# Squares and sums of the delta rule's output taken chunk by chunk, and one logarithm and exponential for all four sets

## The edit

The squares and the sums move into the chunk loop. Behind chunk `c`'s copies ACT squares that chunk of all four sets (4 x 128 = 512 columns) into one of two small buffers, and waits beforehand for its own copies and, from the third chunk on, for the sum of chunk `c - 2`. DVE sums chunk `c - 1` behind `state_out(c)` and `value_rows(c + 2)`; the last two sums stand behind the loop. The epsilon, logarithm, exponential and refinement are then done once, on 4 x 136 = 544 columns. The four multiplications of the rows stay one for each set, and follow each other on DVE. The tiles `osum`, `oy` and `ot` have another place, which overlaps `x2`; so POOL's copy into `x2` now also waits for the last of those multiplications. The transposes, the copies to `oT` and all that follows have the same text as before.

```diff
+        UOc = cut(R3, [NS, NC, P])
-        sqo = cut(41264, [NC, HG, HD])
-        osum = cut(43440, [NC * HG])
-        oy = cut(43576, [NC * HG])
-        ot = cut(43712, [NC * HG])
+        sqo = [cut(43520 + 512 * n, [NS, HG, HD]) for n in range(2)]
+        osum = cut(TAIL + 3072, [NS, NC, HG])
+        oy = cut(TAIL + 3616, [NS, NC, HG])
+        ot = cut(TAIL + 1024, [NS, NC, HG])
...
             pool.wait_ge(a_done, 2 * NC)
+            pool.wait_ge(on_ready, NS)
             st.link(nc.gpsimd.tensor_copy(x2[:, :, C], token2[:, :]))
...
-
+                act.wait_ge(u_ready, 2 * c + 2)
+                if c >= 2:
+                    act.wait_ge(osum_ready, c - 1)
+                nc.scalar.activation(sqo[c % 2].rearrange("p s h d -> p s (h d)"), UOc[:, :, c, :], ACT.Square
+                                     ).then_inc(osq_ready, 1)
+
+            act.wait_ge(ov_ready, 1)
+            nc.scalar.activation(oy, osum, ACT.Ln).then_inc(act_step, 1)
+            act.wait_ge(act_step, 4)
+            nc.scalar.activation(oy, oy, ACT.Exp, scale=-0.5).then_inc(ov_near, 1)
             for s in range(NS):
-                act.wait_ge(u_ready, 2 * NC)
-                if s:
-                    act.wait_ge(osum_ready, s)
-                nc.scalar.activation(sqo.rearrange("p c h d -> p (c h d)"), UO[s].rearrange("p c x -> p (c x)"),
-                                     ACT.Square).then_inc(osq_ready, 1)
-                act.wait_ge(ov_ready, s + 1)
-                nc.scalar.activation(oy, osum, ACT.Ln).then_inc(act_step, 1)
-                act.wait_ge(act_step, s + 4)
-                nc.scalar.activation(oy, oy, ACT.Exp, scale=-0.5).then_inc(ov_near, 1)
                 for k in range(5 * s, 5 * s + 5):
...
+            def squares_summed(c):
+
+                dve.wait_ge(osq_ready, c + 1)
+                V.tensor_reduce(osum[:, :, c, :], sqo[c % 2], AX, ALU.add).then_inc(osum_ready, 1)
+
             for c in range(NC - 1):
                 state_out(c)
                 if c + 2 < NC:
                     value_rows(c + 2)
-
+                if c:
+                    squares_summed(c - 1)
+            squares_summed(NC - 2)
+            squares_summed(NC - 1)
+
+            flat = [a.rearrange("p s c h -> p (s c h)") for a in (osum, oy, ot)]
+            dve.wait_ge(osum_ready, NC)
+            V.scalar_tensor_tensor(out=flat[0], in0=flat[0], scalar=1.0 / HD, in1=epsq[:, :], op0=ALU.mult, op1=ALU.add
+                                   ).then_inc(ov_ready, 1)
+            dve.wait_ge(ov_near, 1)
+            st.link(V.tensor_tensor(flat[2], flat[1], flat[1], ALU.mult))
+            st.link(V.scalar_tensor_tensor(out=flat[2], in0=flat[2], scalar=-0.5, in1=flat[0], op0=ALU.mult, op1=ALU.mult))
+            st.link(V.scalar_tensor_tensor(out=flat[1], in0=flat[2], scalar=1.5, in1=flat[1], op0=ALU.add, op1=ALU.mult))
             for s in range(NS):
-                dve.wait_ge(osq_ready, s + 1)
-                V.tensor_reduce(osum.rearrange("p (c h) -> p c h", c=NC), sqo, AX, ALU.add).then_inc(osum_ready, 1)
...
                 rows = UO[s].rearrange("p c (h d) -> p (c h) d", h=HG)
-                V.tensor_tensor(rows, rows, oy.unsqueeze(2).to_broadcast([P, NC * HG, HD]), ALU.mult
+                V.tensor_tensor(rows, rows, oy[:, s].rearrange("p c h -> p (c h)").unsqueeze(2).to_broadcast([P, NC * HG, HD]), ALU.mult
                                 ).then_inc(on_ready, 1)
```

More of the change, by code:

```diff
@@ L1241, in _ @@
                     value_rows(c + 2)
-            for s in range(NS):
-                dve.wait_ge(osq_ready, s + 1)
-                V.tensor_reduce(osum.rearrange("p (c h) -> p c h", c=NC), sqo, AX, ALU.add).then_inc(osum_ready, 1)
[L1246 to L1253, removed]
+                if c:
[10 more added lines that the diff above has]
+            st.link(V.scalar_tensor_tensor(out=flat[1], in0=flat[2], scalar=1.5, in1=flat[1], op0=ALU.add, op1=ALU.mult))
+            for s in range(NS):
                 rows = UO[s].rearrange("p c (h d) -> p (c h) d", h=HG)
-                V.tensor_tensor(rows, rows, oy.unsqueeze(2).to_broadcast([P, NC * HG, HD]), ALU.mult
+                V.tensor_tensor(rows, rows, oy[:, s].rearrange("p c h -> p (c h)").unsqueeze(2).to_broadcast([P, NC * HG, HD]), ALU.mult
                                 ).then_inc(on_ready, 1)
```

## The program it belongs to

```python
def step(S, inp):
    q_t, k_t, v_t, b_t = inp
    v_new = (v_t - einsum('bhd,bhdm->bhm', k_t, S)) * b_t[..., None]
    S = S + einsum('bhd,bhm->bhdm', k_t, v_new)
    o_t = einsum('bhd,bhdm->bhm', q_t, S)
    return (S, o_t)
...
S, o = jax.lax.scan(step, S0, (ql, kl, vl, bl))
o = o * jax.lax.rsqrt(mean(o * o, axis=-1, keepdims=True) + EPS) * o_norm_w
out = o.transpose(0, 2, 1, 3).reshape(b, l, HIDDEN) @ Wo.T
```

## Baseline

| What | Value |
|---|---|
| median of three runs | 929.04 us |
| the profiled execution's own time | 930.5 us |
| its span, first to last instruction | 928.7 us |
| PE, matrix products busy | 578.1 us (62%) |
| DVE busy | 434.4 us (47%) |
| ACT busy | 283.0 us (30%) |
| POOL busy | 177.7 us (19%) |
| chain that ended last | PE 47%, DVE 20%, issue 11%, DMA 7%, ACT 5% of the span |

### Profiler output for the unedited kernel

One profiled execution on the slowest core, in us unless ns is written; L12 is line 12 of the kernel. 1 busy time (PEld: TensorE's weight loads), 2 busy tenths in 40 slices (PEclk: granted clock), 3 DMA queues, 4 the chain that ended last, 5 costly groups with the idle time before them and its releaser, 6 DMA issues.

```text
span 928.7 us, 18846 instructions
## 1 busy us (share of the span) xinstructions
PE 578.1 (62%) x7188; PEld 413.9 (45%) x7189; DVE 434.4 (47%) x1036; ACT 283.0 (30%) x606; POOL 177.7 (19%) x214
## 2 busy tenths in 40 slices
PE   2887777766604030027766633585499999999960
PEld 2665555544503020025555522464266666666640
DVE  1698787868249994014433344567111111111116
ACT  1044545438711130026111133111133333333323
POOL 4222222110300000043333200047211111111112
PEclk9887979779955575559555555776699999999995
DMA  5000000001980036550000078013211111111117
GB/s 145 23 24 24 25 24 23 1 1 35 242 208 3 1 47 109 186 140 4 4 5 5 4 272 272 0 58 123 73 41 46 45 45 45 45 45 45 46 30 271
DMA packets 48804, 64.63 MB, mean 70 GB/s; under 512 B 7352, under 2 KB 38104, under 8 KB 48608
## 3 DMA queue, kind: packets, MB, share of 16 engines
q1 hardware_dynamic: 44128, 51.94, 19.7%
q0 software_dynamic: 3520, 9.49, 2.9%
q10 hardware_dynamic: 1088, 2.23, 1.1%
HBM read 37.49 MB, written 21.56 MB: 64 GB/s over the span
## 4 chain that ended last, share of the span: by engine, by line
PE 47%; DVE 20%; issue 11%; DMA 7%; SPq 5%; ACT 5%; POOL 4%; DVEq 0%; ACTq 0%; POOLq 0%
PE ps L1742 15%; PE ps L1757 7%; DVE arena L1141 4%; DVE arena L1064 3%; PE ps L1491 3%; PE ps L1654 2%; PE ps L1460 2%; POOL expert_in L691 2%; PE ps L1618 2%; SPq L529 2%; PE ps L1640 2%; PE ps L1750 2%; PE ps L1600 2%; PE ps L1677 2%; ACT arena L448 2%
## 5 line engine op out<-in xcount | busy, mean ns | idle before, releaser
L1742 PE MATMUL ps<-arena 128*128 x320 | 152.8, 601 | 1.1 <-ACT arena L924 1.1
L1407 DVE TENSOR_TENSOR pair_id<-other,arena 128x1 uint32<-128x1 f32 x40 | 6.4, 159 | 182.2 <-DMA pair_out<-arena,pair_id 182.1
L699 POOL DMA_INDIRECT pair_out<-arena,pair_id x40 | 38.5, 963 | 206.7 <-ACT arena L939 203.7
L1742 PEld LDWEIGHTS ps<-arena 128*128 128x128 f32 x320 | 58.5, 193 | 43.8 <-issue 41.8
L1757 PE MATMUL ps<-arena 128*128 x320 | 75.8, 380 | 0.8 <-ACT arena L934 0.8
L1064 DVE SCALAR_TENSOR_TENSOR arena<-arena,taps 128x257 f32<-128x257 f32 x144 | 63.8, 511 | 10.2 <-ACT arena L746 10.1
L1600 PE MATMUL ps<-arena 64*32 64x64 f32 x1088 | 17.6, 250 | 81.6 <-DVE arena L1218 73.7
L1491 PE MATMUL ps<-arena 128*128 128x257 f32 (+1 forms) x192 | 58.4, 457 | 5.2 <-ACT arena L735 4.9
L1757 PEld LDWEIGHTS ps<-arena 128*128 128x128 f32 x320 | 57.8, 190 | 7.6 <-issue 1.5
L1600 PEld LDWEIGHTS ps<-arena 64*32 64x32 f32 x1088 | 13.6, 118 | 86.2 <-issue 86.0
L1491 PEld LDWEIGHTS ps<-arena 128*128 128x128 f32 x192 | 42.8, 231 | 18.7 <-ACT arena L746 4.7
(11 more groups left out here) (211 smaller groups left out, 1127.1 us busy)
## 6 DMA issues: line engine op xcount, KB each, us to landing
arena<-in_W SPq DMA_DIRECT2D x24, 512.0 KB, 8.7
arena<-expert_in SPq DMA_DIRECT2D x40, 129.0 KB, 2.0
gram<-arena SPq DMA_DIRECT2D x16, 272.0 KB, 6.0
arena<-gram SPq DMA_DIRECT2D x4, 1088.0 KB, 11.0
arena<-pair_out SPq DMA_DIRECT2D x8, 512.0 KB, 6.9
v_rows<-arena SPq DMA_DIRECT2D x16, 136.0 KB, 8.0
k_rows<-arena SPq DMA_DIRECT2D x16, 136.0 KB, 4.1
arena<-arena ACTq DMA_DIRECT2D x8, 272.0 KB
```

The source lines that it names most:

```text
L699: nc.gpsimd.indirect_dma_start(out=pair_out, out_offset=bass.IndirectOffsetOnAxis(ap=pair_id[:, j.slot:j.slot + 1], axis=0), in_=ys[:, j.s ...
L1742: last = mm(ps[:, bank + j.slot, :], xsT[:, j.slot, c * P:(c + 1) * P], w[:, ds(e, 1), c, :].rearrange("p o f -> p (o f)"), start=(c == 0) ...
```

## Forecast, written ahead of the run

A serial four-set staircase behind the chunk loop (51.96 us) was taken to lie wholly on the chain; saving 31.9 us from the profiled 930.5 gave 898.6, so 897 us for a median of runs, range 892 to 905.

## Measured

New time over old: 0.965, so faster.

The changed kernel takes 893.08 us (median of four runs, 891.68 to 897.9) against 927.88 us for the kernel before in the same comparison. The ratio is 0.965, 95% interval 0.9616 to 0.9684. In a second comparison on one chip it took 894.24 us (six runs, 891.21 to 903.83) against 925.2: 0.9684, 0.9638 to 0.973. The forecast was 897, range 892 to 905.

What follows compares the result with a forecast made beforehand.

Steps and rivals of the forecast that it cites:

- Steps 1 and 2: Chunk loop: 17 squares on ACT (0.63 us each) and 17 sums on DVE (0.69) fit idle gaps and cost nothing.
- Step 3: New waits of ACT's squares, DVE's sums and POOL's copy into `x2`: all cost nothing, and as little could be gained.
- Step 4: Head of the normalisation, last square to set 0's transposes: 8.25 us instead of 9.02, a change of -0.77.
- Step 5: Sets 1 to 3 leave the chain except PE's transposes, ending at 559.7 instead of 591.56: 31.9 us saved, between 28.7 and 33.7.
- Steps 6 and 7: Later `w3` loads cost nothing; output product and expert search shift whole, PE's clock giving or taking up to 3.3 us, none taken.
- The sum: Whole kernel: profiled 930.5 us less 31.9 saved gives 898.6, forecast as 897 for a median of runs.
- Rival A: Transposes behind the loop all stay at 1.2 GHz: 28.7 us saved, 900.3, or 903.6 with slow output products; chance 0.2.
- Rival B: Weight load collides with the output product, which waits: 915.9 us at worst, likely 899 to 901; chance 0.12.
- Rivals C and D: Chunk loop: C, PE's gaps grow, up to 956 us; D, square and sum stay on the chain, 918.2; chance 0.03 each.
- rival C: PE's 24 unexplained gaps in the chunk loop grow through ACT's and DVE's added instructions: slower, up to 956 us; chance 0.03.

Runs made afterwards that it cites:

- the batching alone: Changed kernel with squares and sums back behind the loop, whole sets in two buffers; one logarithm, exponential and refinement for all sets stays: 903.63 us, ratio 0.977.
- the loop's part alone: Changed kernel with squares and sums still in the chunk loop, but epsilon, logarithm, exponential and refinement again set by set: 911.24 us, ratio 0.9846.
- the 44 transposes: Changed kernel with 44 transposes of a constant on PE between the loop and the first set's transposes: 895.27 us, ratio 0.9661.
- the 66 transposes: Changed kernel with output products started earlier among the transposes, plus 66 constant transposes on PE before set 0: 889.78 us, ratio 0.9632.

## Review

### Why the prediction was right, step by step

- **Steps 1 and 2**, squares and sums hidden in the loop: right. A square takes 0.63 us and a sum 0.67 to 0.69, and outside PE's pauses the loop is as long with them, with more of them, and without them (60.8, 60.4 and 60.8 us).
- **Step 3**, the new waits at nothing: right; POOL's copy came at 549.85 and the first scatter at 575.82.
- **Step 4**, the head, forecast 8.25 us: measured 542.75 - 534.47 = 8.28.
- **Step 5**, the transposes, was mis-sized: 11.9 us forecast, 12.9 measured (542.75 to 555.67). Sets 2 and 3 took 2.74 and 2.54, forecast 2.7. What is over is set 1. It started 4.23 us behind set 0 and not 3.71: set 0 took its full 3.89, and PE waited 0.34 for the copy of a bank across the sets' border, for which the forecast had no term. And it took 3.4 us for 2.7, as the clock was still low at its start (0.53 in the mean from 546.4 to 548.5).
- **Steps 6 and 7**: `w3` was issued at 550.0 and the load was over near 569, no one waited; the output product's chain took what it took before, 20.16 us for 20.22. That is in part luck: with the same text there it took 18.4 us in the trace of the batching alone, at a mean clock of 0.91, and 21.8 in that of the loop's part alone, at 0.66.
- **The sum**: 31.9 us forecast, 30.8 and 31.3 measured in two pairs of traces. The time came out 4 us below the forecast in the first comparison and 3 in the second, though the change saved 1 us less than forecast. In the second the kernel before was itself at 925.2 us, not 929.04, and the difference of 31.0 is what the traces show. In the first the difference is 34.8, some 4 us more than the change saves in a trace. The traces show spread of that size ahead of the loop, for which the forecast had only the 1.5 us between the profiled execution and the median; that it is the cause in the runs without a trace isn't shown.
- **Rival A** fell with the clock in the changed kernel, where PE had stood still for 8.7 us before set 0, and most plainly in the 44 transposes, during which PE did nothing else. The Trainium skill ("TensorE: Matmul & The Clock Gate", Part 4: PE-mode transpose) has it that transposes don't open the clock gate; the granted clock of 0.94 and 1.00 here says otherwise, and the measurement decides. The section speaks of TensorE's transpose mode; the trace shows these transposes as products with the identity and doesn't tell whether that mode was on.
- **Rival B**: the output product's chain got no longer beside the load. With a DMA share of 0.75 in the mean it took 20.16 us at a clock of 0.83; in the second trace of the kernel before, with a share of 0.00, 20.1 at 0.82.
- **Rivals C and D**: PE's pauses in the loop are 29.6 us as before, and outside them the loop takes 60.8 us as before. The last section shows what the pauses hang on.

### What to carry to other kernels

A staircase of short dependent steps, repeated for several sets behind a loop, can be cut by moving its per-element part into the idle time of the loop's engines and running the rest once for all sets; read from the loop's own pauses, not from busy shares, whether it fits. Price the work twice, once from the rows for the case that it is hidden and once exposed, and put one instruction more in the loop to see how much room is left. When two traces differ, split the difference by landmarks first: here 5 of 36 us lay ahead of the change, and in the next pair 6 the other way. And take out pauses that come in every version alike before comparing a loop's length.

### What was not expected

The same text reached the loop's first copy anywhere from 442.4 to 449.2 us, over ten executions of kernels that are alike up to there, so a single trace of each kernel can mislead by up to 6.8 us. And the clock stayed at 1.00 through a pause of 2.3 us, only to fall to 0.50 inside the work that followed; behind the 66 transposes, which left a pause of 0.43 us, it stayed up through the set.

The traces also show what PE's pauses in the loop hang on. Between one pause and the next PE's queue passes 256 instructions, products, weight loads and a few waits, every time and in all ten traces. One such stretch in the changed kernel (columns as in the earlier trace rows):

```profile
454.80:458.80 4.00, 2.40 (x128) 2.08 (x128) 0.77 (x2) 1.37 (x3) 1.82 (x2) 0.50 0.02 4
```

And each trace has a DMA queue that is named for instructions (the changed kernel's: packets, MB, share of the span of 16 engines):

```profile
q8 instruction: 51, 0.84, 0.4%
```

These are packets of 16 KB. For each of the 24 pauses of each trace, one of them ends 1.2 to 1.6 us before PE goes on. So it looks as if PE waits here for its own instructions, for a third of the loop's 90 us; no run changed their number to test it. What ACT and DVE were given to do left the pauses as they were, and rival C falls with that.
